# The down projection's rows written straight to token order, and a last stage that loads them in order

### Which function is being tuned?

```python
def _moe_linear(x, router_w, expert_w):          # 8 experts, the best 2 of each token
    logits = x @ router_w.T
    vals, idx = jax.lax.top_k(logits, K)
    probs = jax.nn.softmax(vals, axis=-1)
    onehot = jax.nn.one_hot(idx, n_exp, dtype=x.dtype)
    combine = jnp.einsum('tk,tke->te', probs, onehot)
    out = jnp.zeros((x.shape[0], expert_w.shape[1]), x.dtype)
    for e in range(n_exp):
        out = out + combine[:, e:e + 1] * (x @ expert_w[e].T)
    return out
xt = x.reshape(b * s, h)                          # 2048 x 256
g = _moe_linear(xt, router_gate, w_gate)          # 2048 x 1024
u = _moe_linear(xt, router_up, w_up)
inter = jax.nn.silu(g) * u
d = _moe_linear(inter, router_down, w_down)       # 2048 x 256
```

### What does the change do?

- `sort_by_expert` gets `targets`: the down layer's sort computes for every place of every block the row number that its result is to have in the scratch tensor (choice x 2048 + token; places that hold no assignment get rows of their own behind the first 4096). The slots are no longer computed for it. The block tile number now carries the choice too, as a number counted from the end.
- `expert_layer` with `targets`: GpSimd writes each block's 128 result rows with an indirect transfer to those rows, issued five blocks behind the gathers; SyncE stores nothing there.
- In all three expert layers VectorE's first round of four blocks is unrolled and has no wait for a store.
- The last stage: SyncE issues 16 plain loads of two tiles each, VectorE adds as before, and SyncE stores the output in 8 transfers of two tiles, each behind its two tiles' additions. The separate store of the whole output is gone.

Lines of context that are empty are left out of the diff.

```diff
--- before.py
+++ after.py
@@ -2411,7 +2411,10 @@
     return assignments // P + experts - 1
-def sort_by_expert(nc, S, k, names, masks, experts, top, slots, load=None):
+def sort_by_expert(nc, S, k, names, masks, experts, top, slots, load=None, targets=None):
@@ -2440,6 +2443,9 @@
         here = k2.sb("here", [P, B, J, NBLK], BF16)
         in_block = k2.sb("in_block", [P, B, J, 2, NBLK], BF16)
         token_f = k2.sb("token_f", [P, NBLK])
+        if targets is not None:
+            from_end = k2.sb("from_end", [P, J], BF16)
+            free, second, none = (k2.sb(n, [P, NBLK]) for n in ("free", "second", "none"))
         passed = k2.sb("passed", [1, B, NBLK, E])
         expert_f = k2.sb("expert_f", [1, B, NBLK])
         rank_ps = k2.ps("rank_ps", [P, B, NMM])
@@ -2480,6 +2486,9 @@
                 nc.vector.memset(m16[:, i, J, :], 0.0).then_inc(m_set, 1)
                 for a in range(top):
                     nc.vector.tensor_copy(m16[:, i, a * NT:(a + 1) * NT, :], masks[i][a]).then_inc(m_set, 1)
+            if targets is not None:
+                step.done(nc.vector.tensor_scalar(from_end[:, :], S.column16[:, 0:J], -float(J), None, ALU.add))
+                step.done(nc.vector.tensor_scalar(free[:, :], S.column_id[:, 0:NBLK], float(P), S.partition_id[:, 0:1], ALU.mult, ALU.add))
             dve.wait_ge(ranked, 1)
             ranks = rank_ps[:, :, 0:(J + 1) * E].rearrange("p b (j e) -> p b j e", e=E)
             total = ranks[:, :, J, :]
@@ -2506,8 +2515,9 @@
                                                   S.column16[:, 0:NBLK].unsqueeze(1).to_broadcast([P, J, NBLK]), ALU.is_equal))
                 for a in range(top):
                     tiles = slice(a * NT, (a + 1) * NT)
+                    number = S.column16[:, 0:NT] if targets is None else from_end[:, tiles]
                     nc.vector.tensor_tensor(in_block[:, i, tiles, 0, :], here[:, i, tiles, :],
-                                            S.column16[:, 0:NT].unsqueeze(2).to_broadcast([P, NT, NBLK]), ALU.mult)
+                                            number.unsqueeze(2).to_broadcast([P, NT, NBLK]), ALU.mult)
                 step.done(nc.vector.tensor_scalar(in_block[:, i, :, 1, :], here[:, i, :, :], S.partition_id[:, 0:1], None, ALU.mult))
                 for j in range(0, J, 8):
                     nc.vector.tensor_tensor(in_row[:, i, j:j + 8, :], row16[:, i, j:j + 8].unsqueeze(2).to_broadcast([P, 8, P]),
@@ -2520,7 +2530,25 @@
             step.done(nc.vector.tensor_reduce(expert_f[:, :, :], passed[:, :, :, :], AX.X, ALU.add))
             for i in range(B):
                 step.done(nc.vector.tensor_scalar(chosen[i][:, :], expert_f[:, i, :], E - 1.0, None, ALU.min))
-                step.done(nc.vector.tensor_copy(slots[i][:, :], place[:, i, :]))
+                if targets is None:
+                    step.done(nc.vector.tensor_copy(slots[i][:, :], place[:, i, :]))
+            if targets is not None:
+                assert B == 1 and top == 2
+                dve.wait_ge(inverted, 1)
+                tile, row = token_ps[:, 0, 0:NBLK], token_ps[:, 0, NBLK:2 * NBLK]
+                step.done(nc.vector.tensor_scalar(second[:, :], tile, -float(NT), -float(NT), ALU.is_ge, ALU.mult))
+                step.done(nc.vector.tensor_scalar(none[:, :], tile, 0.0, -float(NT), ALU.is_ge, ALU.mult))
+                step.done(nc.vector.tensor_tensor(second[:, :], second[:, :], none[:, :], ALU.add))
+                step.done(nc.vector.scalar_tensor_tensor(out=token_f[:, :], in0=tile, scalar=float(J), in1=second[:, :],
+                                                         op0=ALU.add, op1=ALU.add))
+                step.done(nc.vector.scalar_tensor_tensor(out=tokens[0][:, :], in0=token_f[:, :], scalar=float(P), in1=row,
+                                                         op0=ALU.mult, op1=ALU.add))
+                step.done(nc.vector.scalar_tensor_tensor(out=none[:, :], in0=tile, scalar=0.0, in1=free[:, :],
+                                                         op0=ALU.is_ge, op1=ALU.mult))
+                step.done(nc.vector.tensor_scalar(token_f[:, :], tile, float(P), float(J * P), ALU.mult, ALU.add))
+                step.done(nc.vector.tensor_tensor(none[:, :], none[:, :], token_f[:, :], ALU.add))
+                step.done(nc.vector.tensor_tensor(targets[:, :], none[:, :], row, ALU.add))
+                return
             for i in range(B):
                 dve.wait_ge(inverted, i + 1)
                 step.done(nc.vector.tensor_scalar(token_f[:, :], token_ps[:, i, 0:NBLK], float(P), None, ALU.mult))
@@ -2533,6 +2561,12 @@
     pool.indirect_dma_start(out=out, out_offset=None, in_=table,
                             in_offset=bass.IndirectOffsetOnAxis(ap=index, axis=0)).then_inc(done.sem, 16)
     done.issued += 1
+def scatter_rows(pool, table, index, rows, done):
+    pool.indirect_dma_start(out=table, out_offset=bass.IndirectOffsetOnAxis(ap=index, axis=0), in_=rows,
+                            in_offset=None).then_inc(done, 16)
 def l2_ffn(nc, S, A, w1, w2, b1, b2, w_in):
@@ -2775,7 +2809,7 @@
                 norm.last_dve(dve)
-def expert_layer(nc, S, tag, w, w_in, table, token, expert, y_dram, blocks, mix=None):
+def expert_layer(nc, S, tag, w, w_in, table, token, expert, y_dram, blocks, mix=None, targets=None):
@@ -2808,16 +2842,27 @@
         @block.gpsimd
         def _(pool):
+            def scatter(b):
+                pool.wait_ge(y_evac, b + 3)
+                scatter_rows(pool, y_dram, targets[:, b:b + 1], yb[:, b % UN, :], stored[b % UN])
             for b in range(blocks):
                 if b >= UN:
                     pool.wait_ge(turned, b - UN + 1)
                 gather_rows(pool, xb[:, b % UN, :], table, token[:, b:b + 1], x_in[b % UN])
+                if targets is not None and b > UN:
+                    scatter(b - UN - 1)
                 if b % 2 and b // 2 < 2 * MIXING:
                     t = b // 2
                     if t >= 2:
                         pool.wait_ge(mixed, t - 1)
                     for c in range(2):
                         gather_rows(pool, rows[:, t % 2, c, :], mix_dram, mix_slot[:, c * NT + t:c * NT + t + 1], fetched[t % 2])
+            if targets is not None:
+                for b in range(blocks - UN - 1, blocks):
+                    scatter(b)
+                for r in range(UN):
+                    pool.wait_ge(stored[r], 16 * (FULL + (r < REST)))
         @block.tensor
         def _(pe):
@@ -2876,13 +2921,12 @@
         def _(dve):
             dve.sem_inc(y_done, 2)
             dve.sem_inc(y_evac, 2)
-            for r in range(UN):
-                dve.sem_inc(stored[r], 16)
-            def iteration(i, count=UN, mixing=False):
+            def iteration(i, count=UN, mixing=False, held=True):
                 for r in range(count):
                     dve.wait_ge(y_done, i * UN + r + 3)
-                    dve.wait_ge(stored[r], i * 16 + 16)
+                    if held:
+                        dve.wait_ge(stored[r], i * 16)
                     nc.vector.tensor_copy(yb[:, r, :], y_ps[:, r % 2, 0:DOUT]).then_inc(y_evac, 1)
                     if mixing and r % 2:
                         t = i * 2 + r // 2
@@ -2891,10 +2935,11 @@
                         nc.vector.scalar_tensor_tensor(out=out, in0=rows[:, r // 2, 1, :], scalar=mix_chances[1][:, ds(t, 1)],
                                                        in1=out, op0=ALU.mult, op1=ALU.add).then_inc(mixed, 1)
+            iteration(0, mixing=mix, held=False)
             if mix:
-                with dve.Fori(0, MIXING) as i:
+                with dve.Fori(1, MIXING) as i:
                     iteration(i, mixing=True)
-            with dve.Fori(MIXING, FULL) as i:
+            with dve.Fori(max(MIXING, 1), FULL) as i:
                 iteration(i)
             iteration(FULL, REST)
@@ -2905,14 +2950,16 @@
                     sp.wait_ge(y_evac, i * UN + r + 3)
                     sp.dma_start(y_dram[ds((i * UN + r) * P, P), :], yb[:, r, :]).then_inc(stored[r], 16)
+            if targets is not None:
+                return
             with sp.Fori(0, FULL) as i:
                 iteration(i)
             iteration(FULL, REST)
             for r in range(UN):
-                sp.wait_ge(stored[r], 16 * (FULL + 1 + (r < REST)))
-def l3_ffn(nc, S, A, w_gate, gate_in):
+                sp.wait_ge(stored[r], 16 * (FULL + (r < REST)))
+def l3_ffn(nc, S, A, out, w_gate, gate_in):
@@ -2926,12 +2973,13 @@
         k = Scope(nc, ctx, "_l3n")
         inter_dram = nc.dram_tensor("l3_inter", (N, F), F32, kind="Internal").ap()
         y_dram = [nc.dram_tensor("l3_y_" + n, (NBLK * P, F), F32, kind="Internal").ap() for n in names]
-        down_dram = nc.dram_tensor("l3_y_down", (NBLK * P, D), F32, kind="Internal").ap()
+        down_dram = nc.dram_tensor("l3_y_down", (TOP * N + NBLK * P, D), F32, kind="Internal").ap()
         logits = k.sb("logits", [P, NT, E])
```

(43 more changed lines are left out.)

### What did one profiled run look like?

One profiled execution on the slowest core, in us unless ns is written; L12 is line 12 of the kernel. 1 busy time (PEld: TensorE's weight loads), 2 busy tenths in 40 slices (PEclk: granted clock), 3 DMA queues, 4 the chain that ended last, 5 costly groups with the idle time before them and its releaser, 6 DMA issues. The chain is left out here.

```text
span 2232.6 us, 28489 instructions
## 1 busy us (share of the span) xinstructions
PE 1797.5 (81%) x9391; PEld 1137.9 (51%) x9395; DVE 1121.7 (50%) x1767; ACT 804.6 (36%) x1267; POOL 679.1 (30%) x474
## 2 busy tenths in 40 slices
PE   3757899999996896886599947983998996959990
PEld 1424344444445675345367736762443443948880
DVE  5785777677764776472422244556332443540002
ACT  4255344444444454663333333560111222612220
POOL 2311757799861200000011022001222443402215
PEclk9578899999998898897599977995998998559995
DMA  3001000000000000307211114014454885855433
GB/s 117 0 1 33 1 1 1 1 1 1 1 1 21 1 1 1 64 1 287 100 31 33 26 51 166 2 38 163 167 177 174 293 290 210 339 198 152 153 113 115
DMA packets 96935, 196.70 MB, mean 88 GB/s; under 512 B 19014, under 2 KB 59168, under 8 KB 96576
## 3 DMA queue, kind: packets, MB, share of 16 engines
q1 hardware_dynamic: 68704, 121.49, 14.7%
q0 software_dynamic: 21984, 73.55, 10.7%
q10 hardware_dynamic: 6144, 0.31, 0.2%
HBM read 131.61 MB, written 63.70 MB: 87 GB/s over the span
## 5 line engine op out<-in xcount | busy, mean ns | idle before, releaser
L1376 DVE TENSOR_REDUCE peak_l0nb<-aux_ps_l0nb 128x2 f32<-128x1024 f32 x123 | 149.8, 1218 | 104.2 <-PE aux_ps_l0nb L1128 104.1
L1297 ACT ACTIVATE probs_l0nb<-st_ps_l0nb 128x1024 f32<-128x1024 f32 x128 | 124.8, 1024 | 100.6 <-PE st_ps_l0nb L1159 100.5
L2842 PE MATMUL y_ps_l_up<-w_up_l3w,xT_l_up 128*128 x312 | 144.3, 606 | 6.7 <-issue 4.1
L2842 PE MATMUL y_ps_l_gate<-w_gate_l3g,xT_l_gate 128*128 x312 | 142.0, 599 | 0.4 <-issue 0.4
L2842 PE MATMUL y_ps_l_down<-w_down_l3n,xT_l_down 128*128 x624 | 142.0, 381 | 0.0
L1172 PE MATMUL out_ps_l0nb<-probs_l0nb,v_l0nb 128*64 128x512 f32 x512 | 135.2, 618 | 0.0
L2533 POOL DMA_INDIRECT xb_l_gate<-xn_scratch,tokengate_l3w x39 | 37.2, 954 | 286.1 <-issue 195.2
L2842 PEld LDWEIGHTS y_ps_l_down<-w_down_l3n,xT_l_down 128*128 128x128 f32 x624 | 116.4, 192 | 14.5
L1395 DVE TENSOR_TENSOR total_l0nb<-probs_l0nb 128x1024 f32<-128x1024 f32 x64 | 109.4, 1712 | 4.4 <-ACT probs_l0nb L1297 4.4
L2886 DVE COPY yb_l_gate<-y_ps_l_gate 128x1024 f32<-128x1024 f32 x39 | 47.7, 1224 | 104.6 <-PE y_ps_l_gate L2842 104.6
L2886 DVE COPY yb_l_up<-y_ps_l_up 128x1024 f32<-128x1024 f32 x39 | 47.8, 1225 | 101.8 <-PE y_ps_l_up L2842 101.8
(11 more groups left out here) (587 smaller groups left out, 4022.5 us busy)
## 6 DMA issues: line engine op xcount, KB each, us to landing
l_y_gate<-yb_l_gate SPq DMA_DIRECT2D x39, 512.0 KB, 3.2
l_y_up<-yb_l_up SPq DMA_DIRECT2D x39, 512.0 KB, 4.9
w_l2w<-L_ffn_w_dram SPq DMA_DIRECT2D x16, 1024.0 KB, 11.9
w_gate_l3g<-L_w_gateT_dram SPq DMA_DIRECT2D x8, 1024.0 KB, 14.3
w_up_l3w<-L_w_upT_dram SPq DMA_DIRECT2D x8, 1024.0 KB, 12.5
l_inter<-w_gate_l3g SPq DMA_DIRECT2D x16, 512.0 KB, 6.0
w_down_l3n<-L_w_downT_dram SPq DMA_DIRECT2D x8, 1024.0 KB, 10.6
l_y_down<-yb_l_down SPq DMA_DIRECT2D x39, 128.0 KB, 1.7
```

The source lines that it names most:

```text
L1297: nc.scalar.activation(probs[:, p % RING, :, :], st_ps[:, j, :, :], ACT.Exp, scale=DH ** -0.5)\
L1376: nc.vector.tensor_reduce(peak2[:, u % 2, r // 2, r % 2, :], row_banks(number)[0][:, :, :], AX.X, ALU.max).then_inc(aux_empty, 1)
L2842: last = nc.tensor.matmul(y_ps[:, r % 2, n * WIDE:(n + 1) * WIDE], xT[:, r % 2, c * P:(c + 1) * P], w[:, ds(e, 1), c, n * WIDE:(n + 1) * W ...
```

### How fast was the old version?

| quantity | value |
|---|---|
| median of 3 runs | 2239.5 us (2237.07 to 2240.58) |
| the profiled execution's own time | 2234.42 us |
| span in the profile | 2232.6 us |
| mean granted TensorE clock | 0.872 |
| TensorE busy | 1797.5 us, 81% of the span |
| VectorE busy | 1121.7 us, 50% |
| ScalarE busy | 804.6 us, 36% |
| GpSimd busy | 679.1 us, 30% |

### Faster or slower?

Change in run time: -0.99%.

| | before | after |
|---|---|---|
| median | 2238.9 us (2237.07 to 2240.58, 4 runs) | 2217.0 us (2213.75 to 2218.74, 4 runs) |
| ratio | | 0.9901, 95% interval 0.9885 to 0.9917 |
| the profiled execution's own time | 2234.42 us | 2213.75 us |
| span in the profile | 2232.6 us | 2211.9 us |
| GpSimd busy | 679.1 us | 687.2 us |

What follows compares the result with a forecast made beforehand. It took TensorE to bound the down layer and GpSimd the end behind it; that end falls from 54.7 to 28.6 us, so 2239.5 - 26 + 1.5 = 2215 us, 8 times in 10 between 2206 and 2225.

Steps and rivals of the forecast that it cites:

- The main cause: Behind the down layer: 38.8 us between the starts of the first and last of 32 indirect gathers leave the path.
- The second part: End of the kernel: the 7.9 us from the one 2.1 MB store's issue to the end leave the path.
- The indirect stores in the layer: Down layer: scatters double GpSimd's transfers from 3.76 us busy in 20 to some 7.5, hidden beneath TensorE, busy all 20.
- The rival: Down layer: scatter behind gather on GpSimd's queue, 2.4 us more for each of 39 blocks, about 2309 us; slower 0.03.
- The way into the last stage: Last eviction to first transfer: 3.6 us as before, plus some 3 for the last scatter landing later before the barrier.
- The last stage's 22 us: Last stage: 20 us for 6.3 MB, limited by bytes, plus 2 for two tiles' additions and the last store's tail.
- The sort: Sort before the down layer: six more small VectorE operations net, 0.20 us and a gap each, about 1.5 us.
- The sum: Whole kernel: 2239.5 us less 26 saved at the end plus 1.5 for sorting, 2215 us.

### Why was the prediction right, and which of its terms were off?

**The main cause.** The change is faster because the last stage no longer waits for GpSimd to issue 32 indirect gathers, one every 1.25 us. In the kernel before VectorE waited 16 times for these rows, 30.2 us in all. From its first transfer to the end of its last addition the last stage took 42.6 us before and 18.7 after, 23.9 us less; with the gathers kept and only the output stored in pieces it stayed at 42.9. With the indirect stores left out too, so that only the plain loads in order and the stores in pieces remained (it then adds the wrong rows, in the same number of bytes), the kernel took 2208.0 us, 1.4% less than before (ratio 0.9864, 0.9847 to 0.9882).

**The second part, the output stored two tiles at a time.** The prediction let all but the last piece run beneath the additions. Done alone in the kernel before, it gave a ratio of 0.9979 (0.9969 to 0.9988), 4.7 us; taken out of the changed kernel, it made the end 5.4 us longer in the profile. Right in mechanism: 8.4 us behind the last addition became 3.5.

**The indirect stores in the layer.** The prediction said that GpSimd's doubled transfers would hide beneath TensorE. They did: GpSimd was busy 8.52 us in 20 instead of 3.76, TensorE all 20, and the layer took 177.1 us after 177.2 before. The rival, gather and scatter one behind the other at 6.8 us a block and a time of 2309 us, did not occur. The trace offers the reason: each of the 39 indirect stores lands in 2.4 us, and the four result buffers are each used again only some 17 us later (four blocks of about 4.3).

**The way into the last stage: the term that was too small.** The prediction took 3.6 us from the last eviction to the first transfer, as before, plus 3 for the later landing, 6.6 in all. It measured 9.7. The landing was not the cost: the last indirect store lands 2.7 us behind the last eviction, where the plain store before had landed after 1.7, so that it is 1.0 us later and not 3. The cost stands behind it, 7.0 us from the landing to the first load. GpSimd goes into the drain ahead of the barrier, and that takes 6.4 us though nothing of its transfers is on the way any more by their semaphores. The proof is the kernel in which the last stage stands in the same block and SyncE waits for the stores' semaphores alone: the drain still lasts 6.4 us, the first load leaves 0.1 us behind the landing and 2.8 us behind the last eviction, and the kernel takes 2208.1 us, ratio 0.9871 (0.9854 to 0.9888). It has all the work of the change and the time of the kernel without indirect stores. The barrier by itself is cheap: with plain stores in the layer it still stands there, and the first load left 0.5 us behind the last store's landing. The Trainium skill's page "DMA: Bandwidth & Descriptors", section "Rules for kernel authors", asks that a transfer which reads what an earlier one wrote be issued behind a wait for the earlier one's completion semaphore. This run agrees: it waits for that alone.

**What the trace of before told of the drain.** The kernel before had a drain of 6.2 us at the same barrier, among GpSimd's sequencer instructions, which no busy time counts. It ran unseen, as GpSimd had issued its last gather 24 us ahead of the last eviction. It ended 5.1 us behind that gather's instruction and 1.6 us behind its landing. Carried over to the last indirect store, these 5.1 us would have put the first load about 6.6 us behind the last eviction (an estimate), just what the prediction allowed. In the changed kernel GpSimd first waits until its stores have landed and only then goes into the drain, which ends 8.2 us behind its last instruction. So the trace of before showed that there is a drain, but not its whole price.

**The last stage's 22 us: right as a sum, and in part by luck.** The prediction gave 20 us to 6.3 MB of traffic and 2 us to two tiles' additions and the last store behind the last load; measured were 22.2 us from the first load to the end. But the last load had landed after 14.6 us, and 7.6 us followed it, 5.4 of them the last two tiles' additions and the last store. Nor did the bytes set the time alone. With the stores taken away from beside the loads, the additions ended no earlier (18.8 us behind the first load, 18.7 in the changed kernel): VectorE adds with one pause of 0.3 us, 0.92 us per tile, 15.1 us for 16 tiles, and only the first load's 3.6 us stand ahead. With half of the additions left out the stretch shrank by only 0.8 us, to 21.4, as the stores then queued behind the loads. Both limits are there, less than 1 us apart, and an estimate from either gives the right time. During the stretch the queues moved 347 to 390 GB/s in most slices:

```profile
GB/s 0 0 0 109 326 349 358 326 269 305 358 290 354 347 354 367 381 367 351 347 347 349 351 349 351 381 385 383 387 379 390 306 330 239 2 189 267 0 0 0
```

The Trainium skill's page "DMA: Bandwidth & Descriptors", section "Specifications", puts the share of HBM for one core at about 358 GB/s; this trace is near it and in some slices above it.

**The sort.** Predicted 1.5 us more, measured 1.1 (20.7 us instead of 19.6 from its start to the layer's first gather). Over all seven kernels it is 19.3 to 19.6 us with the old sort and 20.7 to 21.1 with the new one.

**The sum.** Predicted 26 us off the end and 1.5 back, 2215 us; measured in the profile 22.8 off the end, 1.1 back in the sort and 1.2 in stages ahead of it. That last 1.2 shows no sign of being the change's: the two profiles are already 1.2 us apart at a barrier at 738 us (738.0 before, 739.2 after), ahead of all that the change touches. The median, 2217.0 us, lies 2 us above the predicted time and inside the range of 2206 to 2225. What was missed is the drain, which puts the way into the last stage 3 us beyond the prediction's allowance.

**What stays open.** What the drain does in its 6.4 us. In three more kernels, in which it also began 0.3 us behind the last indirect store's landing, it took the same 6.417 us and so ended 6.8 us behind the landing. Drains that began while gathers were still to run ended 0.7 to 3.2 us behind the last gather's landing. No run tells whether GpSimd's own wait for the stores, ahead of the drain, is what makes the difference, or that they are stores and not gathers. One drain of 6.3 us, at 862.8 us, stands in a layer with no indirect transfer at all; but a reduction over partitions was still to run on GpSimd when it began, and it ended 0.1 us behind that.

### What carries over to other kernels?

An indirect transfer of 128 rows costs GpSimd time to issue, here 1.25 us from one to the next; it is cheap in a stage that another engine bounds and dear in one where nothing else runs, so move it from the latter to the former. But an engine that gets the last work of a stage also brings its drain to the barrier: read the barrier's line for the sequencer's own instructions, or let the next stage wait for semaphores in the same block. When one limit is lifted, work out every limit behind it from rows; here bytes and VectorE lay 0.8 us apart, and halving VectorE's work alone was worth nothing that the times could tell.

### What did the runs show of the hardware?

- GpSimd's drain at the barrier behind the indirect stores lasted 6.417 us in four kernels, though it began 0.3 us after the last of them had landed. At barriers before which GpSimd had done only ordinary work or nothing its drains took 0.03 to 0.55 us, but for one of 6.2 to 6.6 us that a reduction still to run held open.
- Indirect stores of 128 rows of 1 KB landed in 2.4 to 2.5 us each, all 39 of them, beside gathers of 512 KB, and did not slow the layer.
- One transfer of 2.1 MB took 7.5 us to land; in eight pieces beside other work the last piece took 2.1 us.
